# Another order of the attention row blocks in a fused attention and quantized dense kernel

**Profile.** The page is one execution under the profiler, slowest core; times in us unless marked ns, Lnnn a source line. Parts: engine busy times, 40 slices in busy tenths (PEclk is TensorE's granted clock), DMA queues, the critical chain, the costliest instruction groups (busy, mean ns, idle before and its releaser), DMA issues.

```text
span 1581.7 us, 21742 instructions; the slowest of 8 cores (1573.9 to 1581.7 us)
## 1 busy us (share of the span) xinstructions
PE 1533.3 (97%) x7360; PEld 711.7 (45%) x7360; DVE 823.1 (52%) x1602; ACT 436.8 (28%) x814; POOL 347.2 (22%) x285
## 2 busy tenths in 40 slices
PE   7998999999999999999999999999999999999994
PEld 3443444444444444445444444444444454444441
DVE  4636654211434656566776664322325566656566
ACT  4534453222211112122433344212211221122121
POOL 0214820520110101011331850350020101101021
PEclk9999999999999999999999999999999999999997
DMA  8888988113353444435897679412152433445341
GB/s 237 228 218 249 266 226 227 54 45 103 113 123 60 94 108 97 94 89 132 180 228 206 167 181 241 130 54 83 64 172 53 115 82 84 110 96 102 84 106 53
DMA packets 226557, 211.66 MB, mean 134 GB/s; under 512 B 176528, under 2 KB 176528, under 8 KB 226448
## 3 DMA queue, kind: packets, MB, share of 16 engines
q1 hardware_dynamic: 198112, 133.19, 35.7%
q10 hardware_dynamic: 19264, 44.05, 9.0%
q0 software_dynamic: 9072, 33.03, 6.8%
HBM read 122.16 MB, written 45.09 MB: 106 GB/s over the span
## 4 chain that ended last, share of the span: by engine, by line
PE 79%; DVE 8%; DMA 4%; issue 3%; ACT 3%; SPq 1%; POOL 1%; DVEq 0%; ACTq 0%; POOLq 0%
PE ps L861 7%; PE ps L859 7%; PE ps L860 7%; PE ps L840 6%; PE ps L844 6%; PE ps L842 6%; PE ps L894 6%; PE ps L881 5%; PE ps L880 5%; PE ps L882 5%; PE ps L819 5%; PE ps L818 5%; PE ps L820 5%; DMA qt<-qn 2%; SPq L500 1%
## 5 line engine op out<-in xcount | busy, mean ns | idle before, releaser
L859 PE MATMUL ps<-kg,qb 128*128 128x512 bf16 (+3 forms) x640 | 219.2, 347 | 0.0
L860 PE MATMUL ps<-kg,qb 128*128 128x512 bf16 (+3 forms) x640 | 219.2, 347 | 0.0
L861 PE MATMUL ps<-kg,qb 128*128 128x512 bf16 (+3 forms) x640 | 218.9, 347 | 0.0
L765 POOL TENSOR_TENSOR yy<-xc,yy 128x1024 f32<-128x1024 f32 x31 | 72.8, 2348 | 649.0 <-ACT yy L1071 649.0
L880 PE MATMUL ps<-v,pt 128*128 128x512 bf16 x544 | 206.2, 379 | 0.0
L881 PE MATMUL ps<-v,pt 128*128 128x512 bf16 x544 | 206.2, 379 | 0.0
L882 PE MATMUL ps<-v,pt 128*128 128x512 bf16 x544 | 206.2, 379 | 0.0
L894 PE MATMUL ps<-wfb,qt 128*128 128x512 bf16 x512 | 120.2, 389 | 23.8 <-DMA qt<-qn 23.3
L950 ACT ACTIVATE stc<-stc,c 128x1 f32<-128x1 f32 x96 | 28.2, 294 | 392.2 <-DVE stc L1307 207.9
L1218 DVE TENSOR_TENSOR kg<-ps,kg 128x512 bf16<-128x512 f32 x64 | 43.8, 688 | 139.1 <-ACT kg L1000 139.0
L1049 ACT ACTIVATE row<-row,stc 128x1024 f32<-128x1024 f32 (+7 forms) x48 | 43.1, 898 | 243.7 <-DVE stc L1285 243.7
(11 more groups left out here) (181 smaller groups left out, 2738.1 us busy)
## 6 DMA issues: line engine op xcount, KB each, us to landing
ring<-wv_s ACTq DMA_DIRECT2D x56, 512.0 KB, 4.7
qb<-q_s SPq DMA_DIRECT2D x32, 512.0 KB, 4.8
xc<-x POOLq DMA_DIRECT2D x31, 512.0 KB, 5.0
out<-yy POOLq DMA_DIRECT2D x31, 512.0 KB, 5.6
ring<-h_s ACTq DMA_DIRECT2D x28, 512.0 KB, 4.5
xin<-x SPq DMA_DIRECT2D x24, 512.0 KB, 5.5
wv_s<-vso SPq DMA_DIRECT2D x4, 1792.0 KB, 11.2
q_s<-ko SPq DMA_DIRECT2D x12, 512.0 KB, 4.8
```

The source lines that it names most:

```text
L859: T.matmul(ps[:, 0:w], qh, kh, start=(j == 0), stop=False)
L860: T.matmul(ps[:, 0:w], qh, kl, start=False, stop=False)
L861: t = T.matmul(ps[:, 0:w], ql, kh, start=False, stop=(j == EC - 1 and k + 1 < len(ws)))
```

**Starting point.**

| what | value |
|---|---|
| time, median of 3 | 1579.72 us (1578.06 to 1581.03) |
| the profiled execution: its own time | 1582.73 us |
| its span on the slowest core | 1581.7 us (all cores: 1573.9 to 1581.7) |
| PE (tensor engine) busy | 1533.3 us, 97% |
| DVE (VectorE) busy | 823.1 us, 52% |
| ACT (ScalarE) busy | 436.8 us, 28% |
| POOL (GpSimd) busy | 347.2 us, 22% |
| mean granted clock of TensorE, by core | 0.992 to 0.995 |

**Reference program.**

```python
# x: (16, 2048, 1024) f32; WQ, WK, WV: (1024, 1024) f32; w_int8: (1024, 1024) int32
def attn(x, WQ, WK, WV):
    q = einsum('bse,ke->bsk', x, WQ)
    k = einsum('bse,ke->bsk', x, WK)
    v = einsum('bse,ve->bsv', x, WV)
    scores = einsum('bsk,btk->bst', q, k) * 1024 ** -0.5
    masked = where(tril(scores) == 0, -inf, scores)
    return einsum('bst,btv->bsv', softmax(masked), v)

def ffn(x, w_int8, weight_scale, bias):
    x_norm = x * rsqrt(mean(square(x)) + 1e-6)
    x_q = activation_quant(x_norm)            # round to 127 levels of the row's maximum
    return einsum('bsd,od->bso', x_q, w_int8 * weight_scale) + bias

x = x + layernorm(attn(layernorm(x), WQ, WK, WV))
x = x + layernorm(ffn(layernorm(x), w_int8, weight_scale, bias))
```

**Patch.** The list that gives the order of the blocks is another one. The first two and the last five positions hold the same blocks as before; between them the large blocks keep their places, and the small ones 1, 3, 0, 2 and 4 stand in another order. Block 4, which has two pieces of scores, moves from between 12 and 11 to between 11 and 10. No instruction's form changes, and every block is still done once.

```diff
     assert nt == 16
-    return [8, 15, 1, 14, 3, 13, 0, 12, 4, 11, 2, 10, 9, 5, 6, 7]
+    return [8, 15, 0, 14, 1, 13, 2, 12, 3, 11, 4, 10, 9, 5, 6, 7]
```

**Effect.** Run time stayed within half a per cent, up by 0.21%.

| | before | changed order |
|---|---|---|
| median of 22 runs each | 1581.36 us | 1584.51 us |
| ratio, 95% interval | | 1.0021 (1.0013 to 1.0030), that is +3.3 us (+2.1 to +4.7) |
| span of the profiled execution, slowest core | 1581.7 us | 1584.8 us |
| PE busy | 1533.3 us | 1534.0 us |

A few disturbed runs (the highest is 1812.94 us, of the kernel before) are left out of the ratio.

The account below looks back on a forecast made before the run. The prediction took the tensor engine to bound attention almost everywhere, with unchanged work and only its waits changing: 4.7 us a sequence, 9.4 in all, against 6.7, so plus 2.7 us, 1582.4 us, range 1579.3 to 1585.8.

Parts of the forecast that it names:

- The wait for the probabilities of 14 and for the rows of 0: In 0, 14, 1: softmax of 14 has 7.3 us cover against 9.2, rows of 0 need slightly more; about 2.2 us.
- The rows of 1 behind 13: In 1, 13, 2: again 28.0 us of cover, with a wider second block; a wait of about 1.1 us per sequence.
- The rows of 2 behind 12: In 2, 12, 3: the product with 12 gives 16.8 us against 18.2; a wait of about 1.4 us per sequence.
- Block 4's wait: Between 12 and 11, 15.5 us covered 18.0; 2.9 and 2.7 us, gone with 10 and 9 behind block 4.
- 9.4 less 6.7: New waits in both sequences, 4.7 us each, against the old waits of 3.1 and 3.6 us: plus 2.7 us.
- The strongest way to the other side: Unseen slack in softmax of 14 and small epilogues; only removed waits count, about 1575.5 us; faster by over 0.2%: 0.10.

**Why the prediction was right.**

The changed order was forecast to be 2.7 us slower (1582.4 us from 1579.7), with 0.46 for a change within 0.2% and 0.44 for a slower kernel. Measured: 3.3 us slower (+2.1 to +4.7), ratio 1.0021, just over the 0.2%; the interval (1.0013 to 1.0030) leaves open on which side of it the change lies.

**The main cause.** The tensor engine bounds attention, its work was the same (busy 1533.3 and 1534.0 us), and the order only decides which of that work runs while a softmax or a quantization is under way. Between 0, 14 and 1 there is too little: while the vector and scalar engines and a transposing DMA make the probabilities of 14, which takes 9.3 us, the tensor engine has the product of block 0 with the values, a dense layer and the scores of block 1, together 7.3 us. The engine waits 2.28 us for them in each sequence, on every core, where it didn't wait before. With this wait, and those for the rows of 0, 1 and 2, it stood still for 10.8 us in both sequences, against 6.9 before. With blocks 1 and 3 of the changed order exchanged, so that 0 and 3 stand around 14, this wait is gone, and the kernel took 1577.41 us, 0.9979 of before (0.9967 to 0.9991).

**Point by point, per sequence.**

- "Rows" are a block's quantized rows, which its dense layer waits for. The wait for the probabilities of 14 and for the rows of 0 was forecast at 2.2 us together, from 9.2 us of softmax and transposing DMA against 7.3 us of cover. It measured 2.28 and 0.25.
- The rows of 1 behind 13: 1.1 us forecast, 1.15 measured, against 0.68 for the rows of 3 in that place before. The tensor engine's work under the chain is the same, 28.0 us by the forecast and 28.1 to 28.2 in the traces. From the last scores of 13 to the issue of the DMA it was 23.3 us where it had been 22.8, as a mean of 8 cores and both sequences. The forecast put this down to the wider block 2; no run separates that from the other blocks that moved.
- The rows of 2 behind 12: 1.4 us forecast, 1.74 measured. The forecast took 18.2 us from the scores of 3 to the landing of the rows, and the mean of 8 cores and both sequences is 18.3, with 5.7 us of it in the transposing DMA. What it left out is that the dense layer starts 0.25 us after the landing. The slowest core's 19.2 us, with a DMA of 6.8 us, is an exception.
- Block 4's wait goes away: forecast at 2.9 and 2.7 us in the two sequences; the cores' mean was 2.76 before and 0 after.
- Later waits hardly take a delay back. The forecast assumed that they take nothing. Nine matmuls (1.94 us) put ahead of the product of 14 in the order before left the later waits at 3.2 us a sequence (3.4 without them), and the kernel took 4.9 us more (ratio 1.0031). With twenty (4.3 us) in the changed order the later waits shrank by 0.4 us a sequence.

**What the prediction left out: the clock.** It counted a microsecond of waiting as one microsecond. In the records, a wait of 2.0 to 3.8 us is in some cores followed by 3.4 us with the granted clock at half, 1.2 GHz, in which a dense layer takes 5.30 us and not 3.61: 1.7 us more. There were 6 such spells in the reordered part on 8 cores before and 9 (7 in another profile) after, so by these profiles the term is 0.2 to 0.6 us a core for the change itself and the sum came out right without it. The mean granted clock over all the runs compared, 0.993 in both orders, doesn't show a difference, so that it was so small is not to the forecast's credit. In the experiments it was of the size of the effect: with nine matmuls (1.94 us a sequence) in the wait for the probabilities the kernel had no spell in this part and took 1.0004 of before, and with twenty it had none either and took only about 1.3 us more than the changed order, where 3.6 to 4.1 were expected.

The forecast's sum of 2.7 us was 9.4 less 6.7; the traces have 10.8 less 6.9, so 3.9 us of waits, and by the profiles 0.2 to 0.6 us of spells on top. The new waits were forecast 1.4 us too short, the old ones 0.2 too short, and the spells not at all. The time of the slowest core rose by 3.3 us, less than this balance and nearer to the forecast, but its interval of 2.1 to 4.7 us holds both.

The strongest way to the other side, that the new waits are hidden and only the removed ones count (1575.5 us), fell with the wait of 2.2 to 2.4 us in every core and sequence. Its 1575.5 doesn't follow from the forecast's own terms either: 1579.7 less the 6.7 us of removed waits is 1573.0, and less the 5.6 us of block 4 alone 1574.1. Nor is it that the small blocks stand in ascending order: with the small ones descending, which puts only 1 and 0 around 11, the kernel took 1589.10 us, 1.0058 of before.

**What to carry to other kernels.**

In a software pipeline over blocks of unequal size, list for every stage that takes its data from another engine what the bounding engine does in between, in its own time, and compare with the length of that chain read from the trace. In this kernel the sum over the pairs of neighbours decided, not whether sizes ascend or descend, and a single exchange of two blocks moved this kernel by 6.6 us (1.0021 to 0.9979 of before). Read the length of a chain over all cores: the slowest core can hold an exceptional one. When a wait of the tensor engine is removed or made, look at the granted clock behind it: the wait may have cost more than its length.

**What was not expected of the hardware.**

- A wait of 2.32 us, at whose end the clock was still granted at 2.4 GHz, was followed 1.3 us later by 3.4 us at 1.2 GHz, in the middle of matmuls without a gap. Such a spell cost a dense layer 1.7 us. Cores of one execution differ: of two waits for the same rows, the one of 2.52 us had a spell behind it and the one of 2.92 us had none.
- Filling a wait with matmuls whose result is thrown away made the kernel faster: 1.0004 of before with nine, 1.0021 and 1.0023 without. The spells in this part fell from 9 and 7 to none, and the mean granted clock over the runs compared rose from 0.993 to 0.995.
- The transposing DMA of one block's quantized rows took from 5.2 to 6.8 us, at unchanged size, among the cores and sequences of one execution.
